# The second FFN's second product in three f16 passes instead of one f32 product

**Profiler page.** One profiled execution on the slowest core, in us unless ns is written; L12 is line 12 of the kernel. 1 busy time (PEld: TensorE's weight loads), 2 busy tenths in 40 slices (PEclk: granted clock), 3 DMA queues, 4 the chain that ended last, 5 costly groups with the idle time before them and its releaser, 6 DMA issues. The chain is left out here.

```text
span 818.2 us, 30776 instructions
## 1 busy us (share of the span) xinstructions
PE 777.2 (95%) x10683; PEld 637.6 (78%) x10683; DVE 622.3 (76%) x2406; ACT 557.8 (68%) x1125; POOL 475.8 (58%) x892
## 2 busy tenths in 40 slices
PE   3999999999999989999999999999999999979995
PEld 2777777777788858888888888888888888558884
DVE  4799999998777766888888888888888888734442
ACT  1688888886455557777777777777777777447772
POOL 6645777772011155586676776776776776604554
PEclk9999999999999999999999999999999999999998
DMA  8804999800200000000000000000000000023100
GB/s 215 309 3 150 265 246 236 184 1 3 72 1 0 0 1 2 3 7 7 7 0 7 7 7 7 3 3 7 7 7 7 0 7 7 10 67 87 38 30 21
DMA packets 56160, 41.65 MB, mean 51 GB/s; under 512 B 3900, under 2 KB 51654, under 8 KB 55859
## 3 DMA queue, kind: packets, MB, share of 16 engines
q1 hardware_dynamic: 52400, 36.39, 17.6%
q0 software_dynamic: 2272, 4.27, 1.6%
q10 hardware_dynamic: 1440, 0.40, 0.4%
HBM read 18.07 MB, written 23.44 MB: 51 GB/s over the span
## 5 line engine op out<-in xcount | busy, mean ns | idle before, releaser
L1650 PE MATMUL l_pv<-l_Z,l_probs 128*128 128x129 f32 x1024 | 164.1, 284 | 0.5 <-DVE l_acc L1159 0.5
L1650 PEld LDWEIGHTS l_pv<-l_Z,l_probs 128*128 128x128 f32 x1024 | 138.4, 191 | 20.1 <-DVE l_acc L1159 4.9
L1430 POOL TENSOR_TENSOR l_qk_lo<-w,l_qk_hi 128x512 f16<-128x512 f32 x132 | 148.8, 1159 | 0.8 <-ACT l_qk_hi L1510 0.8
L1159 DVE SCALAR_TENSOR_TENSOR x_sb<-l_pv,l_inv,x_sb 128x128 f32 (+1 forms) x256 | 89.8, 351 | 35.3 <-DVE l_inv L1146 6.9
L52 PE MATMUL l_tz<-M,cT 128*128 128x512 f16 x396 | 107.3, 380 | 0.0
L1494 ACT ACTIVATE l_probs<-l_b 128x512 f32<-128x512 f32 x128 | 72.8, 595 | 50.6 <-PE l_b L1616 50.5
L1484 ACT ACTIVATE w<-l_qk_bank 128x512 f32<-128x512 f32 x129 | 77.0, 597 | 43.8 <-PE l_qk_bank L52 42.1
L520 DVE TENSOR_REDUCE n_shared<-fold_bank 128x4 f32<-128x512 f32 x128 | 87.3, 682 | 9.5 <-PE fold_bank L735 9.4
L1136 DVE TENSOR_REDUCE l_neg_max<-l_a 128x4 f32<-128x512 f32 x132 | 85.9, 682 | 2.3 <-PE l_a L1594 1.8
L1488 ACT ACTIVATE l_qk_hi<-w 128x512 f16<-128x512 f32 x129 | 80.5, 624 | 1.0
L1499 ACT ACTIVATE l_Z<-l_tz 128x512 f32<-128x512 f32 x128 | 76.6, 599 | 3.6
(11 more groups left out here) (276 smaller groups left out, 2265.3 us busy)
## 6 DMA issues: line engine op xcount, KB each, us to landing
expert_rows<-empty_row SPq DMA_DIRECT2D x8, 2178.0 KB, 24.4
x_sb<-expert_rows SPq DMA_DIRECT2D x36, 66.0 KB, 2.3
x_sb<-in_x SPq DMA_DIRECT2D x4, 512.0 KB, 6.9
ctx_sb<-in_ctx SPq DMA_DIRECT2D x4, 512.0 KB, 8.2
w<-in_L_ffn_w SPq DMA_DIRECT2D x1, 2048.0 KB, 9.3
w_raw<-in_L_ffn_gate_w SPq DMA_DIRECT2D x1, 1408.0 KB, 9.2
w_raw<-in_L_ffn_up_w SPq DMA_DIRECT2D x1, 1408.0 KB, 11.5
downT<-in_L_ffn_down_w SPq DMA_DIRECT2D x2, 512.0 KB, 4.2
```

What stands on the lines that cost most here:

```text
L1159: nc.vector.scalar_tensor_tensor(out=total, in0=O[:, h, 0:P], scalar=inv[:, j:j + 1], in1=total, op0=ALU.mult, op1=ALU.add).then_inc(summe ...
L1430: nc.gpsimd.tensor_tensor(qk_lo[:, w, m, Q * u:Q * u + Q].rearrange("p t n -> p (t n)"), qk[:, u, m, :], qk_hi[:, w, m, Q * u:Q * u + Q].r ...
L1650: last = nc.tensor.matmul(pv_bank[m % 2][:, h * (P + 1):(h + 1) * (P + 1)], probs[:, 2 * m + h, :], Z[:, w, 2 * m + h, :], start=True, sto ...
```

**Timings so far.**

- median of 3 runs: 820.46 us
- profiled execution, its time / its span: 819.96 us / 818.2 us
- busy in the span: TensorE, weight loads, VectorE, ScalarE, GpSimd: 777.2, 637.6, 622.3, 557.8, 475.8 us
- second FFN, 740 to 800 us: TensorE busy: 59.56 of 60 us
- the same stretch: VectorE, ScalarE busy: 29.61, 41.68 us
- chain of waits, 720 to 818 us: f16 products L52, second product L1946, transposes L1938: 36.1%, 23.4%, 12.0%
- GpSimd in the first FFN: power L365, mean of one, idle before all 20: 1.008 us, 87.9 us
- GpSimd subtraction of 128 x 512 elements (L1430): 1.159 us

**Task.**

```python
routing_indices = jnp.argmax(router_logits, axis=-1)
for e in range(E):
    mask = (routing_indices == e)[..., None]
    xe = jnp.where(mask, hidden_states, 0.0)
    g = jnp.einsum('sbh,ih->sbi', xe, gate_w[e])      # H 128, I 352
    u = jnp.einsum('sbh,ih->sbi', xe, up_w[e])
    ye = jnp.einsum('sbi,hi->sbh', jax.nn.silu(g) * u, down_w[e])
    out = out + jnp.where(mask, ye, 0.0)
```

**Patch.** The down weights are kept as two f16 arrays, high and low, in the room of the f32 array. They are loaded in f32 into a spare part of the raw weight buffer, and GpSimd splits them in the first FFN. In the second FFN ScalarE writes the transposed hidden activations as f16, VectorE subtracts these from PSUM to get the low half, and the second product takes three f16 passes per chunk, nine per tile, where it had three f32 products.

```diff
-    k.downT = sb("downT", [P, 3, E, P])
+    k.down = sb("down", [P, 2, 3, E, P], F16)
+    k.down_hi, k.down_lo = k.down[:, 0], k.down[:, 1]
...
+    k.down_raw = k.w_raw[:, 8 * P:8 * P + 3 * E * P].rearrange("p (c e n) -> p c e n", c=3, e=E)
...
             def _(pool):
+                def split_down(m, e):
+                    half = bass.ds(m * (P // 2), P // 2)
+                    raw, hi, lo = (t[:, :, e, half] for t in (k.down_raw, k.down_hi, k.down_lo))
+                    nc.gpsimd.tensor_copy(hi, raw).then_inc(k.down_hi_ready, 1)
+                    pool.wait_ge(k.down_hi_ready, m * E + e + 1)
+                    nc.gpsimd.tensor_tensor(lo, raw, hi, ALU.subtract).then_inc(k.down_lo_ready, 1)
+
                 with pool.Fori(0, 2) as m:
                     for e in range(E):
                         norms.deviations(pool, m * E + e + 4, e % 2)
+                        if e == 0:
+                            pool.wait_ge(k.down_landed, 16 * len(CHUNKS))
+                        split_down(m, e)
...
-        hidT = sb("hidT", [P, 2, WIDE])
+        hidT = sb("hidT", [P, 2, 2, WIDE], F16)
+        hidT_hi, hidT_lo = hidT[:, 0], hidT[:, 1]
...
+                def hidden_lo(n, w):
+                    dve.wait_ge(hidT_hi_ready, n + 1)
+                    nc.vector.tensor_tensor(hidT_lo[:, w, :], hT_bank[w][:, 0:WIDE], hidT_hi[:, w, :], ALU.subtract).then_inc(hidT_lo_ready, 1)
...
                             transposed_lo(i + 1, 1 - p)
+                        if live(0) and not (begins and v == 0) or live(-1) and v == 0:
+                            hidden_lo(U * i + v - 1, (p + v + 1) % 2)
                         if v < 2 and live(-1):
                             results(i - 1, v + 1, half_i - 1 + p, 1 - p)
...
-                    nc.scalar.activation(hidT[:, w, :], hT_bank[w][:, 0:WIDE], ACT.Copy).then_inc(hidT_ready, 1)
+                    nc.scalar.activation(hidT_hi[:, w, :], hT_bank[w][:, 0:WIDE], ACT.Copy).then_inc(hidT_hi_ready, 1)
...
-                    pe.wait_ge(hidT_ready, n + 1)
+                    pe.wait_ge(hidT_lo_ready, n + 1)
...
                     for c, (_, height) in enumerate(CHUNKS):
-                        last = nc.tensor.matmul(out_bank[:, 0:P], hidT[0:height, w, c * P:c * P + P],
-                                                k.downT[0:height, c, bass.ds(e, 1), :].rearrange("p a n -> p (a n)"),
-                                                start=c == 0, stop=c == len(CHUNKS) - 1)
+                        hi, lo = (t[0:height, w, c * P:c * P + P] for t in (hidT_hi, hidT_lo))
+                        down_hi, down_lo = (t[0:height, c, bass.ds(e, 1), :].rearrange("p a n -> p (a n)") for t in (k.down_hi, k.down_lo))
+                        last = both_products(nc, out_bank[:, 0:P], [(hi, down_hi), (lo, down_hi), (hi, down_lo)],
+                                             start=c == 0, stop=c == len(CHUNKS) - 1)
...
-                pe.wait_ge(k.down_landed, 16 * len(CHUNKS))
+                pe.wait_ge(k.down_lo_ready, 2 * E)
```

More of the change, by code:

```diff
@@ L127, in prepare @@
     k.down_landed = ctx.enter_context(nc.semaphore("down_landed"))
+    k.down_hi_ready = ctx.enter_context(nc.semaphore("down_hi_ready"))
+    k.down_lo_ready = ctx.enter_context(nc.semaphore("down_lo_ready"))
     with ExitStack() as tmp:
@@ L424, in first_attention @@
         neg_maxT = sb("neg_maxT", [P, P], BF16)
-        probs = (k.downT[:, 0:2].rearrange("p c e n -> p (c e n)").rearrange("p (r n) -> p r n", r=R),
+        spare = k.down[:, :, :, :, :].rearrange("p s c e n -> p (s c e n)").bitcast(F32)
+        probs = (spare[:, 0:2 * E * P].rearrange("p (r n) -> p r n", r=R),
                  k.M[:, :, :, :].rearrange("p a h n -> p (a h n)").bitcast(F32).rearrange("p (r n) -> p r n", r=R))
-        sums = k.downT[:, 2].rearrange("p e n -> p (e n)")[:, 0:4 * P]
+        sums = spare[:, 2 * E * P:2 * E * P + 4 * P]
         inv = sb("inv", [P, H])
@@ L871, in _ @@
                 for c, (c0, rows) in enumerate(CHUNKS):
-                    sp.dma_start(k.downT[0:rows, c, :, :].rearrange("p e n -> p (e n)"), A["L1_ffn_down_w"][c0:c0 + rows, :]).then_inc(k.down_landed, 16)
+                    sp.dma_start(k.down_raw[0:rows, c, :, :].rearrange("p e n -> p (e n)"), A["L1_ffn_down_w"][c0:c0 + rows, :]).then_inc(k.down_landed, 16)
             @block.vector
@@ L1760, in second_ffn @@
         names = ("zeroed taker_ready hn_ready T_moved T_hi_ready T_lo_ready gate_done up_done "
-                 "silu_ready hid_ready hidT_moved hidT_ready down_done token_ready result_ready stored_even stored_odd").split()
+                 "silu_ready hid_ready hidT_moved hidT_hi_ready hidT_lo_ready down_done token_ready result_ready stored_even stored_odd").split()
         (zeroed, taker_ready, hn_ready, T_moved, T_hi_ready, T_lo_ready, gate_done, up_done,
-         silu_ready, hid_ready, hidT_moved, hidT_ready, down_done, token_ready, result_ready, stored_even, stored_odd) = map(sem, names)
+         silu_ready, hid_ready, hidT_moved, hidT_hi_ready, hidT_lo_ready, down_done, token_ready, result_ready, stored_even, stored_odd) = map(sem, names)
         stored = (stored_even, stored_odd)
```

**Estimate beforehand.** The prediction took TensorE, busy nearly throughout the second FFN, as the bound: 820.5 us, less 6 for cheaper passes, plus 2.5 for waiting on VectorE and exposed address instructions, gives 817.0 us, range 814.4 to 820.3.

**Outcome.** Run time went up by 1.0%.

The changed kernel takes 828.17 us, the median of 5 runs (825.65 to 830.52), where the kernel before took 820.46 us. The ratio is 1.0101 with a 95% interval of 1.008 to 1.0122, so it is 7.7 us slower, and 6.6 to 10.0 us by the interval.

The account below looks back on a forecast made before the run.

Parts of the forecast that it names:

- Nine f16 passes in 0.50 us for 0.67, about 6 us off: Second FFN's second product: passes 0.056 us apart save 0.17 us a tile, about 6 us over 36 tiles.
- I estimate 0.2 us a step for this wait, 2.5 us over 13 steps: Second FFN: TensorE's next second product waits for VectorE's result, and address instructions get exposed; 2.5 us added.
- VectorE's order: Step's middle tile: hidden, first low half, new low half at 761.32, result at 761.78, ending 762.13; product wanted at 762.04.
- 46 ns each: TensorE's address instructions in the second FFN, more per tile after the change, were put at 46 ns each.
- Most of it in that tile, since the first tile of a step has extra transposes that hide it: Second FFN: most of the 0.2 us a step of waiting falls in the step's middle tile.
- Nothing there waits for them: First FFN: GpSimd's sixteen splits, about 1 us each, fit into its 4 us idle ahead of each power, costing nothing.
- The strongest way to the other side: Second FFN: all three tiles wait for VectorE and address instructions, 7.8 us against 6, giving 822 us; slower had chance 0.08.

**Why the prediction was wrong.**

**The main cause.** The change was forecast to save 3.5 us (817.0 us, range 814.4 to 820.3), and cost 7.7. The second FFN became 8.0 us longer (86.6 us from its first to its last hidden transpose, where it was 78.6) because TensorE's instruction queue lost its lead over the array. The queue needs 1.83 us from its last wait of a step to the next step's first weight load, where it needed 1.43, it is released 0.25 us later by VectorE, and the array has 0.14 us less work in the meantime (0.53 us of passes for 0.67). The gap of 0.73 to 0.78 us in each step's start is what is left, and behind the step's middle tile another 0.4 us is lost to the queue. With the address instructions of the second product taken out alone (each tile takes a fixed expert's weights), the changed kernel took 819.6 us; with both these and VectorE's new subtraction out, 815.0 us.

**Nine f16 passes in 0.50 us for 0.67, about 6 us off: right.** With nothing else in the way the second FFN took 72.7 us where it was 78.6 before, 5.95 us less. In the changed kernel four of the loads in a row stand at 775.326, 775.382, 775.438 and 775.494, 0.056 us apart. The Trainium skill, "TensorE: Matmul & The Clock Gate", section "Wait — 56ns, not 53.3ns?", gives 55.6 ns for 128 columns at the full clock, and this trace agrees.

**The step that failed: "I estimate 0.2 us a step for this wait, 2.5 us over 13 steps".** It was a sum of two things, VectorE's late result and exposed address instructions (13 steps of 0.2 us are 2.6), and the two cost 14.0 us: that much the second FFN falls, from 86.65 to 72.68 us, when both are taken out. The three address instructions a tile that the kernel before had too go with them, but nothing shows that they had cost it anything: its period of 6.22 us is 0.2 us over the array's own work in a step (three times 0.67 + 0.90 + 0.33, and 0.33), and so is that of the kernel with both out, 5.72 us (0.50 for 0.67). VectorE's order was read rightly: in the middle tile the result starts 0.46 us after the new subtraction and takes 0.34 us, as forecast. That the queue would lose its lead was said too. The error was the price: the forecast had the result miss the array's next product by 0.1 us and put 0.2 us a step, and it did not count all the work that the queue has between that wait and the next load. In the kernel before, this work of 1.43 us was just covered by the array's, with 0.12 us of gap or none. There was no slack left, so the 0.25 us of lateness, the 0.40 us of more queue work and the 0.14 us of less array work were each lost in full, in every step. Taken out alone, the new subtraction gave 6.1 us back, 0.46 us a step.

**"46 ns each": mis-sized by its rate.** The address instructions were named, at their recorded duration. They start 0.124 us apart, so the three more of a tile are 0.37 us and not 0.14. Taken out, all six of a tile (with four smaller register instructions a step) gave back 8.7 us. The Trainium skill, "Perfetto Trace Analysis", section "Per-instruction lifecycle: what the profiler-reported window actually captures", says that the profiler shows only the execution of a sequencer's own instruction, and not its fetch, decode and wait; the 46 ns recorded within 124 ns here agree.

**"Most of it in that tile, since the first tile of a step has extra transposes that hide it", that tile being the middle one of three: half right.** Behind the first tile's second product, where the extra transposes are, nothing is lost (0.51 us for 0.50), and behind the middle tile's 0.4 us a step is. The larger part, almost 1 us for 0.2 before, lies behind the last tile's, at the start of the next step, because there the queue also reads and unpacks the expert numbers (0.30 us for the read, 0.93 us from its start to the next load). The forecast did not count this work at all, although the kernel before does it too: there it was hidden but for 0.2 us a step. Moved ahead of the wait, it gave back 4.2 us of 8.0, and the kernel took 825.1 us. Less came back than the gap's size, since the passes behind it then stretched to 0.74 and 0.91 us.

**"Nothing there waits for them", of GpSimd's splits: wrong at one place.** The sixteen fit into idle time, but the last ends 1.03 us after the last power, and the end of the first FFN waits for every engine. TensorE then idles 3.5 us where it idled 2.1. The splits alone, added to the kernel before, cost 1.4 us (0.3 to 2.5).

**"The strongest way to the other side", 822 us:** its mechanism, that all tiles wait for VectorE and for address instructions, was the one that happened, in two tiles of three; it was priced at 7.8 us against 6 (0.2 us a tile), and the runs show 14.0 against 6.

With the measured terms the sum is 820.5 - 6 + 14.0 + 1.4 = 829.9 us, inside the 827.0 to 830.5 of the interval and 1.7 us over the median. The 6 and the 14.0 come from the same stretch, so together they only give back its 8.0 us; and 0.6 us is left out, by which the part behind the last hidden transpose got shorter (11.2 us for 11.8). The kernel with both causes out checks the terms by its time: 819.2 - 5.95 + 1.4 = 814.6 us, and it took 815.0. What stays open: how much of the 7.7 us is the hand-over in the typical run. With the splits ahead of the power its trace was that of before, but the kernel took 829.1 us, so no gain of that edit is shown.

**What to carry to other kernels.**

When a product is split into more and shorter ones, count what the engine's instruction queue has to do for them, register work above all, at the distance between its records and not at their durations, and compare it with the array time that hides it. Then find the queue's last wait ahead of its longest piece of register work: where nothing is left to hide that work, an engine that releases this wait later costs its lateness in full, at each such wait (here 0.40 us a step by the waits, 0.46 by the run without it). And work put into an idle engine is free only if its last piece does not end the stage.

**What the runs showed of the hardware.**

- TensorE's address instructions start 0.124 us apart though each is recorded with 0.046 us; six for a tile are 0.75 us, more than the 0.50 us that the nine passes need on the array.
- TensorE's clock at the hand-over. In the changed kernel's profiled run TensorE was idle from 291.7 to 295.2 us, and the granted clock was 0.50 of full speed, which is 1.2 GHz, from 294 us on; it was back at 1.00 by 301. Three stretches of the same kernel (busy us of each engine, then granted clock, DMA share, GB/s):

```profile
290.00:295.00 5.00, 1.74 (x10) 1.41 (x10) 2.86 (x17) 2.03 (x5) 1.85 (x3) 0.90 0.00 0
295.00:300.00 5.00, 4.79 (x24) 2.86 (x24) 2.36 (x14) 2.71 (x4) 3.95 (x12) 0.50 0.00 2
300.00:305.00 5.00, 4.47 (x45) 2.83 (x44) 1.63 (x29) 2.51 (x5) 1.71 (x5) 0.92 0.01 3
```

  With the splits ahead of the power the same stretch has 1.00 throughout:

```profile
295.00:300.00 5.00, 4.53 (x38) 2.36 (x37) 1.88 (x6) 3.74 (x7) 4.24 (x13) 1.00 0.02 5
```

  The fall is not certain: without the low half, TensorE was idle there for 3.1 us, as long as in two of the five kernels where the clock fell, the clock stayed at 1.00, and the hand-over took 21.1 us, 1.0 us over that of before, which is the wait alone. Where the clock fell the idle time was 3.1 to 3.5 us, 1.0 to 1.4 over that of before, and the hand-over took 22.3 to 23.9 us. So by estimate the fall adds 0.8 to 2.4 us to the wait in single runs.
